# First edge pass of a graph network on one core: earlier record loads and feature spreads, edge products in twos, weights made in the stage before

### What does this kernel compute?

```python
h = relu(layernorm(x))
m = concatenate([h[src], w], axis=1)            # w: 3 features of each edge
tmp = relu(m @ W1.T + b1)
h_N = segment_sum(tmp, dst, num_segments=6250)
h_lin = relu(concatenate([h, h_N], axis=1) @ W2.T)
x = x + h_lin / max(norm(h_lin), 1e-12)
```

### What does the change do?

- Pair records are fetched twelve ahead in the first pass instead of eight; the `plain` passes keep eight.
- ScalarE spreads the features two steps ahead of the pair instead of at it, and TensorE transposes them one step ahead; the copy back comes in the pair's step.
- The products are made for two pairs at a time, two steps behind instead of four at a time four steps behind. The wait for the gathered rows (`landed`) stands in TensorE's queue ahead of them, and no longer in VectorE's ahead of `pre`.
- In TensorE's step the sum of the pair eight back now comes ahead of the products.
- The weights `w27` are laid out in `pair_stage`: SyncE's 36 small transfers after VectorE's split of three rows, which stands between its tables for `dst` and those for `src`. ScalarE clears the sums `c.acc` there, where VectorE did so at the start of the pass.

```diff
@@ -41,7 +41,8 @@
...
 AHEAD = 6
-EARLY = 8
+EARLY = {"edge_mlp": 12, "plain": 8}
+NEED_LAG = {"edge_mlp": 2, "plain": 0}
 AWAY = 131072.0
...
@@ -902,8 +903,9 @@
...
         base_f, table, done = c.pair_base[self.kind], c.pair_table[self.kind], c.done[self.kind]
-        ahead, ahead_got = LAG[PAIR_MODE[self.kind]], GOT_LAG[PAIR_MODE[self.kind]]
-        share = SHARE[PAIR_MODE[self.kind]]
+        mode = PAIR_MODE[self.kind]
+        ahead, ahead_got, ahead_need, ahead_rec = LAG[mode], GOT_LAG[mode], NEED_LAG[mode], U - EARLY[mode]
+        share = SHARE[mode]
         most = float(c.sh.COLS - 1)
...
@@ -939,8 +941,8 @@
...
         nc.vector.tensor_scalar(self.at_i[64:65, :], self.at[64:65, :], most, None, ALU.min)
-        nc.vector.tensor_scalar(table[32:33, EARLY:EARLY + NT], self.at[32:33, :], most, float(P), ALU.min, ALU.mult)
-        link(nc.vector.tensor_scalar(table[96:97, ahead_got // share:(ahead_got + NT) // share], self.at[96:97, share - 1::share],
+        nc.vector.tensor_scalar(table[32:33, ahead_rec:ahead_rec + NT], self.at[32:33, :], most, float(P), ALU.min, ALU.mult)
+        link(nc.vector.tensor_scalar(table[96:97, ahead_need // share:(ahead_need + NT) // share], self.at[96:97, share - 1::share],
                                      most, 1.0, ALU.min, ALU.add))
...
@@ -971,15 +973,41 @@
...
         ps = [st.enter_context(nc.psum_tensor(f"ps{k}_pairs", [P, 512], F32)) for k in range(7)]
-        numbered = nc.alloc_semaphore("numbered_pairs")
+        w_part = st.enter_context(nc.sbuf_tensor("w_part", [3, 3, D], BF16))
+        w_rest = st.enter_context(nc.sbuf_tensor("w_rest", [3, D], F32))
+        w1b = st.enter_context(nc.sbuf_tensor("w1b", [3, D], F32))
+        numbered, w_in, w_split, w_laid, padded = [nc.alloc_semaphore(f"{x}_pairs") for x in (
+            "numbered", "w_in", "w_split", "w_laid", "padded")]
         of_dst, of_src = PairTables(nc, c, "dst", st, (tile_no, ps)), PairTables(nc, c, "src", st, (tile_no, ps))
...
         block = st.enter_context(nc.Block())
+
+        @block.sync
+        def _(sp):
+            sp.dma_start(w1b[:, :], c.w1t_in[D:D + 3, :]).then_inc(w_in, 16)
+            sp.wait_ge(padded, 1)
+            sp.wait_ge(w_split, 5)
+            for k in range(4):
+                for j in range(3):
+                    for i in range(3):
+                        r = 32 * k + 9 * j + 3 * i
+                        sp.dma_start(c.w27[r:r + 3, :], w_part[:, j, :]).then_inc(w_laid, 16)
+            sp.wait_ge(w_laid, 36 * 16)
+
+        @block.scalar
+        def _(act):
+            blank = c.iota[:, :].unsqueeze(1)
+            flat = c.acc[:, :, :].rearrange("p b w -> p (b w)")
+            whole = (sh.NB + 1) * XW // P
+            nc.scalar.activation(flat[:, 0:whole * P].rearrange("p (n q) -> p n q", q=P), blank.to_broadcast([P, whole, P]), ACT.Copy,
+                                 scale=0.0)
+            nc.scalar.activation(flat[:, whole * P:], c.iota[:, 0:(sh.NB + 1) * XW - whole * P], ACT.Copy, scale=0.0)
 
...
                            allow_small_or_imprecise_dtypes=True).then_inc(numbered, 1)
+            nc.gpsimd.memset(c.w27[:, :], 0.0).then_inc(padded, 1)
             scatter.run(pool)
...
@@ -991,6 +1019,15 @@
...
             of_dst.dve(dve)
+            dve.wait_ge(w_in, 16)
+            for n, instruction in enumerate((
+                    lambda: nc.vector.tensor_copy(w_part[:, 0, :], w1b[:, :]),
+                    lambda: nc.vector.tensor_tensor(w_rest[:, :], w1b[:, :], w_part[:, 0, :], ALU.subtract),
+                    lambda: nc.vector.tensor_copy(w_part[:, 1, :], w_rest[:, :]),
+                    lambda: nc.vector.tensor_tensor(w_rest[:, :], w_rest[:, :], w_part[:, 1, :], ALU.subtract),
+                    lambda: nc.vector.tensor_copy(w_part[:, 2, :], w_rest[:, :]))):
+                instruction().then_inc(w_split, 1)
+                dve.wait_ge(w_split, n + 1)
             of_src.dve(dve)
...
@@ -1003,7 +1040,7 @@
...
     rec_d = c.rec_dst if kind == "dst" else c.rec_src
-    lag, got_lag = LAG[mode], GOT_LAG[mode]
+    lag, got_lag, need_lag, early = LAG[mode], GOT_LAG[mode], NEED_LAG[mode], EARLY[mode]
     mlp = mode == "edge_mlp"
...
@@ -1025,14 +1062,11 @@
...
             feat = sb("feat", [P, 2, P], BF16)
-            w27 = sb("w27", [P, D], BF16)
-            w_part = sb("w_part", [3, 3, D], BF16)
-            w_rest = sb("w_rest", [3, D], F32)
             msg = sb("msg", [P, 8, D], F32)
             pre = sb("pre", [P, 4, D], F32)
-            w1b = sb("w1b", [3, D], F32)
-            turned, feats, edged, pres, msgs, w_in = [sem(x) for x in ("turned", "feats", "edged", "pres", "msgs", "w_in")]
-            spreads, w_split, w_laid, padded = sem("spreads"), sem("w_split"), sem("w_laid"), sem("padded")
+            turned, feats, edged, pres, msgs = [sem(x) for x in ("turned", "feats", "edged", "pres", "msgs")]
+            spreads, padded = sem("spreads"), sem("padded")
+            w27 = c.w27
             psF = st.enter_context(nc.psum_tensor(f"psF_{nm}", [P, 1024], BF16))
...
@@ -1058,15 +1092,6 @@
...
         def _(sp):
-            if mlp:
-                sp.dma_start(w1b[:, :], c.w1t_in[D:D + 3, :]).then_inc(w_in, 16)
-                sp.wait_ge(padded, 2)
-                sp.wait_ge(w_split, 5)
-                for k in range(4):
-                    for j in range(3):
-                        for i in range(3):
-                            r = 32 * k + 9 * j + 3 * i
-                            sp.dma_start(w27[r:r + 3, :], w_part[:, j, :]).then_inc(w_laid, 16)
             gate = Gate(sp, c.passed["sp"])
...
@@ -1084,13 +1109,10 @@
...
             tiles.run(sp, step, lag=AHEAD)
-            if mlp:
-                sp.wait_ge(w_laid, 36 * 16)
 
...
             if mlp:
-                nc.gpsimd.memset(w27[:, :], 0.0).then_inc(padded, 1)
                 nc.gpsimd.memset(spread[:, :, :, :], 0.0).then_inc(padded, 1)
...
@@ -1109,23 +1131,12 @@
...
         def _(dve):
-            if mlp:
-
-                dve.wait_ge(w_in, 16)
-                for n, instruction in enumerate((
-                        lambda: nc.vector.tensor_copy(w_part[:, 0, :], w1b[:, :]),
-                        lambda: nc.vector.tensor_tensor(w_rest[:, :], w1b[:, :], w_part[:, 0, :], ALU.subtract),
-                        lambda: nc.vector.tensor_copy(w_part[:, 1, :], w_rest[:, :]),
-                        lambda: nc.vector.tensor_tensor(w_rest[:, :], w_rest[:, :], w_part[:, 1, :], ALU.subtract),
-                        lambda: nc.vector.tensor_copy(w_part[:, 2, :], w_rest[:, :]))):
-                    instruction().then_inc(w_split, 1)
-                    dve.wait_ge(w_split, n + 1)
-            nc.vector.memset(c.acc[:, :, :], 0.0).then_inc(cleared, 1)
+            if not mlp:
+                nc.vector.memset(c.acc[:, :, :], 0.0).then_inc(cleared, 1)
 
...
                 slots = Places(nc.vector, (words[64:65, :], got_lag), pairs, got_lag, (U - 1) * AW)
-                needs = Places(nc.vector, (words[96:97, :], got_lag // share), shared, got_lag // share, sh.COLS, least=1)
 
...
@@ -1134,7 +1145,7 @@
...
                     return
-                if isinstance(t[0], int) and t == (0, 0):
+                if not mlp and isinstance(t[0], int) and t == (0, 0):
                     dve.wait_ge(cleared, 1)
...
@@ -1166,11 +1177,8 @@
...
                         slots.load(i)
-                        needs.load(i)
                     if (t := pairs.at(i, u, got_lag)) is not None:
-                        if not t[1] % share:
-                            dve.wait_ge(landed, needs.of(u // share))
-                        dve.wait_ge(edged, fours(t))
+                        dve.wait_ge(edged, pairs.count(t))
                         wait_count(dve, msgs, pairs.count(t, 4))
...
@@ -1181,42 +1189,51 @@
...
         def _(act):
-            head = Places(nc.scalar, (words[32:33, :], EARLY), Ring(sh.NT, EARLY), 0, sh.EP - P)
-            offs = Places(nc.scalar, (words[32:33, :], EARLY), pairs, -EARLY, sh.EP - P)
-            head.load(0)
-            for u in range(EARLY):
-                act.dma_start(rec[:, u, :], rec_d[bass.ds(head.of(u), P), :]).then_inc(rec_in[u], 16)
+            head = Places(nc.scalar, (words[32:33, :], U - early), Ring(sh.NT, 4), 0, sh.EP - P)
+            offs = Places(nc.scalar, (words[32:33, :], U - early), pairs, -early, sh.EP - P)
+            for u in range(early):
+                if u % 4 == 0:
+                    head.load(u // 4)
+                act.dma_start(rec[:, u, :], rec_d[bass.ds(head.of(u % 4), P), :]).then_inc(rec_in[u], 16)
 
...
                     offs.load(i)
-                if (t := pairs.at(i, u, -EARLY)) is not None:
-                    if (old := pairs.at(i, u, U - EARLY)) is not None:
+                if (t := pairs.at(i, u, -early)) is not None:
+                    if (old := pairs.at(i, u, U - early)) is not None:
                         act.wait_ge(hots, fours(old))
```

(81 more changed lines are left out.)

### Where does the old version spend its time?

The page is one execution under the profiler, slowest core; times in us unless marked ns, Lnnn a source line. Parts: engine busy times, 40 slices in busy tenths (PEclk is TensorE's granted clock), DMA queues, the critical chain, the costliest instruction groups (busy, mean ns, idle before and its releaser), DMA issues. The chain is left out here.

```text
span 5757.0 us, 117872 instructions
## 1 busy us (share of the span) xinstructions
PE 3694.3 (64%) x13068; PEld 2405.3 (42%) x13069; DVE 3292.2 (57%) x11050; ACT 1396.5 (24%) x4357; POOL 3830.7 (67%) x4008
## 2 busy tenths in 40 slices
PE   4514676667664697366666665777777626666667
PEld 1402333333344343244444444666666514443445
DVE  7415666666653232355555556777777775555556
ACT  0302333333343110000000034666666320000002
POOL 2765766666667777777777716777777437777773
PEclk8755777777777898677777787988888766777778
DMA  1202444444410343344454423444444235444443
GB/s 54 73 20 63 104 95 98 94 95 91 91 37 3 109 153 119 65 111 111 112 112 112 112 81 85 110 109 109 109 109 109 70 88 112 111 111 111 111 111 98
DMA packets 1094228, 543.72 MB, mean 94 GB/s; under 512 B 905512, under 2 KB 991231, under 8 KB 1093882
## 3 DMA queue, kind: packets, MB, share of 16 engines
q0 software_dynamic: 177920, 424.21, 26.6%
q1 hardware_dynamic: 556152, 105.79, 9.2%
q10 hardware_dynamic: 360064, 12.78, 3.5%
HBM read 458.47 MB, written 83.62 MB: 94 GB/s over the span
## 5 line engine op out<-in xcount | busy, mean ns | idle before, releaser
L1245 PE MATMUL psS_plain_src<-got_plain_src,hot_plain_src 128*128 x3328 | 1318.7, 547 | 820.2 <-SPq L1084 591.1
L1245 PEld LDWEIGHTS psS_plain_src<-got_plain_src,hot_plain_src 128*128 128x128 f32 x3328 | 813.5, 266 | 1325.8 <-issue 1201.0
L1142 DVE TENSOR_TENSOR sums<-sums,psS_plain_src 128x257 f32 x1664 | 700.5, 421 | 874.8 <-PE psS_plain_src L1245 708.2
L1104 POOL DMA_INDIRECT got_edge_mlp_dst<-dram_ptab,tile_rec_edge_mlp_dst x784 | 743.1, 948 | 424.0 <-DMA tile_rec_edge_mlp_dst<-dram_rec_dst 213.6
L518 POOL DMA_INDIRECT dram_rec_src<-rec_src x784 | 766.9, 978 | 340.0 <-issue 253.2
L644 POOL DMA_INDIRECT got_attend_dst<-dram_gtab,recs_attend_dst x832 | 814.9, 979 | 254.5 <-issue 175.2
L1104 POOL DMA_INDIRECT got_plain_src<-dram_htab,tile_rec_plain_src x784 | 744.4, 949 | 241.7 <-issue 215.7
L1104 POOL DMA_INDIRECT got_plain_src<-dram_xtab,tile_rec_plain_src x784 | 743.4, 948 | 241.8 <-issue 219.4
L1264 PE MATMUL psS_edge_mlp_dst<-msg_edge_mlp_dst,hot_edge_mlp_dst 128*128 128x256 f32 x1664 | 690.0, 555 | 179.7 <-DVE sage_sums L1142 118.6
L839 PE MATMUL psS_attend_dst<-msg_attend_dst,hot_attend_dst 128*128 128x264 f32 x1664 | 611.2, 454 | 39.3 <-DVE msg_attend_dst L725 21.2
L1264 PEld LDWEIGHTS psS_edge_mlp_dst<-msg_edge_mlp_dst,hot_edge_mlp_dst 128*128 128x128 f32 x1664 | 388.2, 262 | 405.1 <-issue 177.6
(11 more groups left out here) (331 smaller groups left out, 3873.3 us busy)
## 6 DMA issues: line engine op xcount, KB each, us to landing
dram_xtab<-out_tab SPq DMA_DIRECT2D x48, 1024.0 KB
recs_plain_src<-dram_rec_src ACTq DMA_DIRECT2D x1664, 4.0 KB
tile_rec_plain_src<-dram_rec_src SPq DMA_DIRECT2D x1568, 4.0 KB
recs_edge_mlp_dst<-dram_rec_dst ACTq DMA_DIRECT2D x832, 4.0 KB
recs_attend_dst<-dram_rec_dst SPq DMA_DIRECT2D x832, 4.0 KB
got_attend_dst<-dram_gtab,recs_attend_dst POOLq DMA_INDIRECT x832
dram_rec_src<-rec_src POOLq DMA_INDIRECT x784
tile_rec_edge_mlp_dst<-dram_rec_dst SPq DMA_DIRECT2D x784, 4.0 KB
```

The costliest lines, as they stand in the source:

```text
L1104: nc.gpsimd.indirect_dma_start(got[:, u, 0:width], None, table, bass.IndirectOffsetOnAxis(tile_rec[:, u, index_word:index_word + 1].bitcas ...
L1142: nc.vector.tensor_tensor(here, here, psS[t[1] % banks][:, 0:cols], ALU.add).then_inc(added, 1)
L1245: nc.tensor.matmul(psS[t[1] % banks][:, 0:cols], hot[:, t[1], :], flat[:, bass.ds(slots.of(u), cols)], start=True, stop=True).then_inc(sum ...
```

### What were the times without the change?

| | us |
|---|---|
| median of 3 runs | 5758.61 (5757.67 to 5758.87) |
| the profiled execution | 5758.8 |
| its span, first to last instruction | 5757.0 |
| PE busy in the span | 3694.3 (64%) |
| PEld busy | 2405.3 (42%) |
| DVE busy | 3292.2 (57%) |
| ACT busy | 1396.5 (24%) |
| POOL busy | 3830.7 (67%) |

### What was expected?

A loop of waits was taken to pace the first pass, leaving GpSimd's pace and VectorE's work: 5758.6 - 134 (gathers) - 22 (start) = 5603, set at 5608 us for unseen waits, between 5580 and 5665.

### What happened to the run time?

The edit saved 3.0% of the run time.

| | us |
|---|---|
| median after, 4 runs | 5587.23 (5576.62 to 5591.23) |
| before, beside them | 5758.74 (5757.67 to 5760.27) |
| ratio after / before | 0.9699 (0.9682 to 0.9716), 171.5 us less |
| profiled execution after: span | 5586.2 (before 5757.0) |

A forecast was written before the change was run, and what follows sets the result against it.

The forecast's parts named there:

- the two places of the gain: First pass: gather span 134 us less; its start: first gather 22 us earlier.
- the floor: First pass: GpSimd's pace, 1.25 us per gather or 982 us in all, is left, with VectorE's own work under it.
- the reading of VectorE's idle time: First pass: VectorE idle 292 us ahead of adding product and row, 259 of them for the four products.
- 134 us for the gathers: First pass: the span of the 784 gathers falls from 1136.2 to about 1002 us.
- 22 us for the start: Start of first pass: some 28 us move to the pair stage, which stretches by some 6; 22 us gained.
- waits not yet seen: Whole kernel: ending waits likelier than more gain, so the sum of 5603 us was raised to 5608.
- a loop of waits: First pass: products queue behind the next four pairs' transpose, that behind ScalarE's spread; gathers come 1.45 us apart, not 1.25.
- the 259 us of waiting for products: First pass, VectorE ahead of `pre`: idle time taken as waiting for the four products in TensorE's queue.
- the 1002 that were forecast: First pass: gather span in us, from the 982 us pace plus 20 us of leftover waits.
- 20 us of leftover waits: First pass: counted above 982 us because VectorE, with 871 us of work, would be at least 89% busy.
- the 6 us: Pair stage: the moved transfers, ending near 463 us, would stretch the stage by some 6 us.
- The other side: First pass: VectorE's 259 us wait doubles as TensorE awaits rows first; kernel 5996 us; slower had chance 0.03.

### Why was the prediction right, and what it missed?

The prediction said 5608 us, 151 less than before, with a range of 5580 to 5665; measured were 5587.2 us, 171.5 less. The direction, the two places of the gain and the floor were right; the reading of VectorE's idle time was right only in part, and two terms were too small: 134 us for the gathers, where 143.3 were measured, and 22 us for the start, where 27.7 were. Another 5 us had been added for waits not yet seen.

**What bounds the pass.** The prediction said that a loop of waits paced the gathers at 1.45 us each, and that GpSimd's own 1.25 us would be left. GpSimd's group of gathers, before (500 to 1650 us) and after (480 to 1520 us):

```profile
L1104 POOL DMA_INDIRECT got_edge_mlp_dst<-dram_ptab,tile_rec_edge_mlp_dst x780 | 739.2, 948 | 393.2 <-issue 209.5 <-DMA tile_rec_edge_mlp_dst<-dram_rec_dst 183.6
```

```profile
L1126 POOL DMA_INDIRECT got_edge_mlp_dst<-dram_ptab,tile_rec_edge_mlp_dst x774 | 734.3, 949 | 247.3 <-issue 221.7 <-DMA tile_rec_edge_mlp_dst<-dram_rec_dst 25.6
```

A tile's records are loaded once its slot is free, that is once VectorE has made its `pre`. GpSimd's waits for these records fell from 183.6 to 25.6 us, and the idle time for which the profile names no releaser stayed near 0.3 us for each gather. So the 784 gathers took 992.9 us instead of 1136.2. With VectorE's sums cut to 64 of 256 columns they took 982.9, the pace of the later plain pass, and the kernel 5568.2 us, 18 to 19 less. So the floor is GpSimd's, and lighter sums on VectorE would have added little. But VectorE is close behind: as told below, 106 us more of stops on it made the kernel 103 us longer.

**The loop of waits, the main cause.** The products of four pairs waited behind the transpose of the next four, and that behind ScalarE's spread. In the timeline of the kernel before (995.5 to 998.5 us) the four steps follow one another, and VectorE stands idle for 0.97 us at their end:

```profile
996.18 0.28 ACT L1214 COPY spread_edge_mlp_dst<-recs_edge_mlp_dst 128x108 bf16<-128x108 bf16 x1 [0.33 <-issue]
...
996.76 0.31 PE L1251 MATMUL psF_edge_mlp_dst<-ident_bf,spread_edge_mlp_dst 128*128 128x128 bf16 x1
...
997.01 0.40 PE L1257 MATMUL psE_edge_mlp_dst<-w_edge_mlp_dst,feat_edge_mlp_dst 32*128 32x256 bf16 x4
...
997.72 0.42 DVE L1175 TENSOR_TENSOR pre_edge_mlp_dst<-got_edge_mlp_dst,psE_edge_mlp_dst 128x256 f32<-128x256 f32 x1 [0.97 <-PE psE_edge_mlp_dst L1257]
```

Such waits came about once in four pairs, most of them 0.9 to 1.2 us long. Without the stops for lists that are told below, the idle time ahead of `pre` was 168 us (292.1 less 50 x 2.48) and fell to 24 (105.1 less 50 x 1.62). The change took the loop apart in two ways at once, and the runs show that they overlap. Against the kernel before with the weights moved (ratio 0.9953), spreading early with products in fours and rows awaited on VectorE gave 0.9802, 87 us; products in twos with rows awaited on TensorE, but the spread late, gave 0.9742, 121 us; both together gave 0.9699, 146 us. Either link cut alone is most of the gain; the second one is worth 25 us (the spread) or 59 us (twos and rows). Of these 59, the products in twos are 26 (0.9757 with the rows and their list still on VectorE) and the move of that wait and its list to TensorE is 33. Fetching the records twelve ahead instead of eight is worth nothing: 0.9698 with eight. How much of the twos' part belongs to the order of sum and products within TensorE's step was not tried.

**What the 259 us of waiting for products were.** The prediction took them all as waiting for TensorE. That step failed. Once in each round of sixteen pairs VectorE made a stop of 2.48 us ahead of `pre`, always the same; 45 of these 50 stops the profile put down to the products. In them VectorE read two lists into registers (1319 and 603 ns). 45 x 2.48 is 112 of the 259 us. In a stop like this the products end at nearly the same time as the reads (1003.7 and 1003.8 us in the one looked at), so a part of the 112 would have been waiting for them without the reads; but with the spread early, when they came sooner, the stops kept their 2.5 us. The change moved one list to TensorE together with the wait for rows, the stop fell to 1.61 us, and the prediction counted nothing for it. With the wait and its list back on VectorE the kernel took 33 us more, against 50 x 0.87, some 44 us, of longer stops. With the list read on VectorE only for a wait that was already met, and stops of 3.73 us, it took 103 us more, against 106 us of longer stops. So it was the reading and not the rows that cost VectorE's time. The sum came out close partly by luck: it went by the floor and not by the 259 us, and it had no term for the list. With the list and the wait for rows still on VectorE the gathers took 1026.5 us, 24 more than the 1002 that were forecast. By the Trainium skill (DMA: Bandwidth & Descriptors, Latency and other measured facts) a `tensor_load` has a floor of about 600 ns. The read of eight values in the kernel before took that, 603 ns, and the one of sixteen 1319 ns; but reads of four values on ScalarE's queue took 313 to 328 ns after the change, so the floor does not hold here.

**The load on VectorE.** The prediction added the durations of its large groups, 871 us, called it 89% busy of 982 and counted 20 us of leftover waits. The gather span is 10.9 us above 982, 9 us less than counted. The sum of durations was the wrong measure in two ways that cancelled in part: neighbouring additions overlap, as the timeline of the kernel before shows (start, length), and the stops for the lists, 1.61 and 1.32 us in each round after the change, were not in it.

```profile
1000.16 0.41 DVE L1142 TENSOR_TENSOR sage_sums<-sage_sums,psS_edge_mlp_dst 128x256 f32 x1
1000.49 0.41 DVE L1175 TENSOR_TENSOR pre_edge_mlp_dst<-got_edge_mlp_dst,psE_edge_mlp_dst 128x256 f32<-128x256 f32 x1
1000.83 0.41 DVE L1142 TENSOR_TENSOR sage_sums<-sage_sums,psS_edge_mlp_dst 128x256 f32 x1
```

The starts lie 0.33 us apart, the lengths are 0.41. By an estimate from these figures the overlap of some 1,660 additions takes about 130 us off the sum, and the stops of 51 rounds put about 150 us on.

**The start.** The prediction gave 22 us: 28 us of transfers and loading out of the pass, less 6 us by which the earlier stage would get longer. It had the end of the transfers right (463 us, measured 462.5), but the 6 us were the wrong step: GpSimd's record writes and what follows them already held the stage until 464.3, so the transfers hid behind them. The next stage began at 464.4, and the first gather came 27.7 us earlier. With the weights and the clearing of the sums moved alone, the kernel took 5733.6 us, 25 us less than the 5758.9 beside it.

**The other side.** The case that VectorE would wait for the products of every two pairs as long as it did for every four (5996 us) did not come: its waits that the profile puts down to the products fell from 259 to 24 us, and of the 105 us of idle time ahead of `pre` all but 24 are the stops for the lists (50 of 1.62 us), whoever is named.

### What carries over to other kernels?

Before you count an engine's idle time as waiting for the named releaser, look whether the same length returns with the period of an unrolled loop. If it does, look at what the engine's own queue does there: here it read lists, and the profile named three different releasers for stops of one length. Put register reads of lists, and the waits that need them, on an engine that has room; on VectorE here, 106 us of longer stops cost 103 us and some 44 us cost 33. When two changes cut the same loop of waits, their gains do not add: measure each without the other.

### What did the runs show of the hardware?

- A read of sixteen values from SBUF into VectorE's registers took 1.32 us, one of eight values 0.60 us from entry 8i of its list, and 1.86 us from entry 8i - 1; why was not tried. On TensorE's queue the read of the eight values took 0.59 us (median) from entry 8i, and the first one, seven values from entry 1, 1.90 us. On ScalarE's queue sixteen values took 1.02 us and four 0.31 to 0.33.
- VectorE starts nothing while such a read runs: two reads of 1.32 and 0.60 us made a stop of 2.48 us, reads of 1.32 and 1.86 us one of 3.73. The profile may put this idle time down to another engine, 45 of 50 stops before the change to TensorE's products.
